# The GRU difference moved from VectorE to GpSimd in the round steps of a slot-attention and expert kernel

## The edit

In the steps 1 to STEPS - 3 (= 9) the operation `diff = h_t - nn` is issued by GpSimd, behind its low half `in_lo` and ahead of `w_lo`, instead of by VectorE behind `fac_hl`. It waits for the candidate (`n_act`) and for the scaled difference before it (`zd_ready`), which VectorE's own order guaranteed so far. One `memset` at the start raises `zd_ready` by one, and the other waits on it are raised to match. The differences of the last two steps were on GpSimd, or on VectorE for STEPS - 3 at `lo == STEPS - 2`, and stay there.

```diff
@@ gpsimd @@
+            def difference(s, b):
+
+                pool.wait_ge(n_act, s + 1)
+                pool.wait_ge(zd_ready, s + 1)
+                nc.gpsimd.tensor_tensor(diff[:], h_t[:, b, :], nn[:, b % 2, :], ALU.subtract).then_inc(diff_ready, 1)
+
             def body(k, b, lo):
...
                     if on(1, LAST):
                         pool.wait_ge(w_hi_ready, k)
                     low_half(k + 2, (b + 2) % B)
+                if on(1, STEPS - 3):
+                    difference(k - 1, (b - 1) % B)
                 if on(1, LAST):
 
                     part = bass.ds((k - 1) * WPART, WPART)
                     nc.gpsimd.tensor_tensor(w_lo[:, part], w_ffn[:, part], w_hi[:, part].bitcast(fp32),
...
-            def difference(s):
-
-                pool.wait_ge(n_act, s + 1)
-                pool.wait_ge(zd_ready, s)
-                b = s % B
-                nc.gpsimd.tensor_tensor(diff[:], h_t[:, b, :], nn[:, b % 2, :], ALU.subtract).then_inc(diff_ready, 1)
-
-            difference(STEPS - 2)
+            difference(STEPS - 2, (STEPS - 2) % B)
...
-                        difference(STEPS - 1)
+                        difference(STEPS - 1, (STEPS - 1) % B)
@@ scalar @@
                     if lo == STEPS - 1:
-                        act.wait_ge(zd_ready, k - 1)
+                        act.wait_ge(zd_ready, k)
@@ vector @@
             nc.vector.memset(ones[:], 1.0).then_inc(ones_ready, 1)
+            nc.vector.memset(zd[:, 0:1], 0.0).then_inc(zd_ready, 1)
...
             def new_slots(s, b):
-                dve.wait_ge(zd_ready, s + 1)
+                dve.wait_ge(zd_ready, s + 2)
...
                 if lo == STEPS - 2:
                     first_norm_variances()
-                elif on(1, STEPS - 3):
-                    difference(k - 1, (b - 1) % B)
                 if on(-2, STEPS - 2):
                     dve.wait_ge(fac_turned, k + 3)
```

## The computation

```python
def gru_cell(x, h, wih, whh, bih, bhh):
    gx = x @ wih.T + bih
    gh = h @ whh.T + bhh
    xr, xz, xn = jnp.split(gx, 3, axis=-1)
    hr, hz, hn = jnp.split(gh, 3, axis=-1)
    r = jax.nn.sigmoid(xr + hr)
    z = jax.nn.sigmoid(xz + hz)
    n = jnp.tanh(xn + r * hn)
    return (1.0 - z) * n + z * h          # = n + z * (h - n)
...
for _ in range(NUM_ITERS):                # 3
    sn = rmsnorm(slots, slot_norm_w)
    q_proj = sn @ Wq.T
    scores = jnp.einsum('bkd,bmd->bkm', q_proj, k_proj) * SCALE
    attn = jax.nn.softmax(scores, axis=-2)
    attn = attn / (jnp.sum(attn, axis=-1, keepdims=True) + EPS)
    updates = jnp.einsum('bkm,bmd->bkd', attn, v_proj)
    slots = gru_cell(updates, slots, gru_wih, gru_whh, gru_bih, gru_bhh)
...
h = _gelu(jnp.einsum('td,edf->tef', xt, Wu))
y = jnp.einsum('tef,efd->ted', h, Wd)
moe = jnp.einsum('ted,te->td', y, cw)
```

## Baseline

| what | value |
|---|---|
| median of 3 runs | 274.36 us (273.94 to 275.46) |
| the profiled execution, span | 272.7 us |
| PE busy | 251.3 us (92%) |
| DVE busy | 216.1 us (79%) |
| ACT busy | 168.3 us (62%) |
| POOL busy | 111.4 us (41%) |
| chain that ended last | PE 64%, DVE 25%, issue 6% |
| of it, DVE `fac_hl` (line 701) | 5% |

### One profiled run, no edit

One profiled execution on the slowest core, in us unless ns is written; L12 is line 12 of the kernel. 1 busy time (PEld: TensorE's weight loads), 2 busy tenths in 40 slices (PEclk: granted clock), 3 DMA queues, 4 the chain that ended last, 5 costly groups with the idle time before them and its releaser, 6 DMA issues.

```text
span 272.7 us, 3970 instructions
## 1 busy us (share of the span) xinstructions
PE 251.3 (92%) x1180; PEld 184.4 (68%) x1180; DVE 216.1 (79%) x496; ACT 168.3 (62%) x309; POOL 111.4 (41%) x95
## 2 busy tenths in 40 slices
PE   7779999999999999999899999999989999899993
PEld 5546777876678666876656766777656776566672
DVE  4787659898898989898999998967988679764452
ACT  2436556756675656775875567657666576666661
POOL 7454135523553245302116833264423544235540
PEclk9968799999999999999999999999999999999999
DMA  6930000000000000000000000010000100001001
GB/s 184 326 101 4 0 0 1 2 0 0 1 0 0 0 0 0 2 0 0 4 0 1 0 0 4 0 38 0 4 0 0 38 0 0 0 0 40 2 0 38
DMA packets 7934, 5.39 MB, mean 20 GB/s; under 512 B 435, under 2 KB 7407, under 8 KB 7919
## 3 DMA queue, kind: packets, MB, share of 16 engines
q1 hardware_dynamic: 6687, 4.62, 5.9%
q10 hardware_dynamic: 1232, 0.59, 0.8%
HBM read 4.16 MB, written 1.05 MB: 19 GB/s over the span
## 4 chain that ended last, share of the span: by engine, by line
PE 64%; DVE 25%; issue 6%; ACT 1%; DMA 1%; POOL 0%; DVEq 0%; ACTq 0%; POOLq 0%
PE bank L934 16%; PE bank L935 13%; PE bank L936 13%; DVE fac_hl L701 5%; DVE work L917 4%; PE bank L1012 4%; PE bank L1149 3%; PE bank L1027 3%; PE bank L1045 2%; PE bank L1053 2%; DVE xn_tok L567 2%; PE bank L966 1%; DMA x_tok<-in_x_dram 1%; PE bank L1037 1%; DVE zd L615 1%
## 5 line engine op out<-in xcount | busy, mean ns | idle before, releaser
L332 POOL TENSOR_TENSOR g_lo<-work,g_hi 128x512 fp32r<-128x512 f32 x40 | 52.4, 1314 | 75.1 <-ACT g_hi L487 74.8
L917 DVE TENSOR_TENSOR work<-work,bank 128x512 f32<-128x512 f32 x64 | 43.7, 683 | 22.1 <-ACT work L512 21.2
L512 ACT ACTIVATE work<-bank 128x512 f32<-128x512 f32 x72 | 42.3, 592 | 23.7 <-PE bank L936 17.9
L487 ACT ACTIVATE g_hi<-work 128x512 fp32r<-128x512 f32 x72 | 45.3, 629 | 17.0 <-DVE work L917 16.3
L284 POOL TENSOR_TENSOR fac<-stat,powers 128x4 f32<-128x4 f32 x12 | 14.2, 1182 | 52.5 <-DVE stat L670 52.5
L934 PE MATMUL bank<-g_lo,w_hi 128*128 128x512 f32 x72 | 31.9, 443 | 0.3 <-POOL g_lo L332 0.3
L934 PE MATMUL bank<-in_lo,w_hi 128*128 128x512 f32 (+1 forms) x72 | 30.0, 417 | 1.2 <-DVE work L917 1.1
L936 PE MATMUL bank<-g_hi,w_hi 128*128 128x512 f32 x72 | 28.5, 396 | 0.0
L936 PE MATMUL bank<-in_hi,w_hi 128*128 128x512 f32 (+1 forms) x72 | 28.5, 395 | 0.0
L935 PE MATMUL bank<-in_hi,w_lo 128*128 128x512 f32 (+1 forms) x72 | 28.4, 395 | 0.0
L935 PE MATMUL bank<-g_hi,w_lo 128*128 128x512 f32 x72 | 28.4, 395 | 0.0
(11 more groups left out here) (152 smaller groups left out, 574.5 us busy)
## 6 DMA issues: line engine op xcount, KB each, us to landing
x_tok<-in_x_dram SPq DMA_DIRECT2D x4, 256.0 KB, 6.1
w_ffn<-in_L_ffn_Wu_dram SPq DMA_DIRECT2D x1, 1024.0 KB, 7.6
out_dram<-h_t SPq DMA_DIRECT2D x4, 256.0 KB, 2.3
w_ffn<-in_L_ffn_W_dram SPq DMA_DIRECT2D x2, 128.0 KB, 7.7
gru_nat<-in_L_xattn_gru_wih_dram ACTq DMA_DIRECT2D x1, 192.0 KB, 5.6
gru_nat<-in_L_xattn_gru_whh_dram ACTq DMA_DIRECT2D x1, 192.0 KB, 6.2
ctx_tok<-in_ctx_dram SPq DMA_DIRECT2D x1, 154.0 KB
wk_nat<-in_L_xattn_Wk_dram ACTq DMA_DIRECT2D x1, 64.0 KB, 2.9
```

The costliest lines, as they stand in the source:

```text
L332: nc.gpsimd.tensor_tensor(g_lo[:, f % HLR, :], gc[:, f % GR, :], g_hi[:, f % HLR, :].bitcast(fp32), ALU.subtract).then_inc(g_lo_ready, 1)
L487: nc.scalar.activation(g_hi[:, f % HLR, :], src[:, f % GR, :], ACT.Copy).then_inc(g_hi_ready, 1)
L512: nc.scalar.activation(g[:, f % GR, :], UP[f % UPR][:], ACT.Gelu).then_inc(gelu_done, 1)
L917: nc.vector.tensor_tensor(gc[:, f % GR, :], g[:, f % GR, :], CB[e % 2][:], ALU.mult).then_inc(scaled, 1)
```

## On the chip

Slower: a run takes 9.3% more time than it did.

| | before | after |
|---|---|---|
| median | 274.91 us (4 runs, 273.94 to 279.01) | 300.21 us (4 runs, 298.46 to 300.81) |
| the profiled execution, span | 272.7 us | 299.1 us |
| mean granted clock of TensorE | 0.979 | 0.909 |

The ratio is 1.0927 (95% interval 1.0853 to 1.1): the change makes the kernel 9% slower.

A forecast was written before the change was run, and what follows sets the result against it. The prediction took TensorE to be full in the eight split-weight steps except for its 0.64 us wait for the factors. Adding 8 x 1.25 = 10 us and about 0.5 us (ninth step) gave about +10.5 us: 284.5 us, range 272.5 to 286.5.

The forecast's parts named there:

- the cast of the factors was on the path, held by GpSimd: Eight round steps: TensorE waits 0.64 us for factors; VectorE's cast takes 1.35 us instead of 0.17, ending behind GpSimd's w_lo.
- taking the difference off VectorE is worth next to nothing: Round steps: 0.69 us leaves VectorE, but lies behind fac_hl beside TensorE's transpose and scores; worth about nothing.
- the difference starts ahead of the cast: Round steps, GpSimd: difference starts at about 88.62, ahead of the cast at 88.70; margin under 0.1 us.
- the other outcome, with the cast first: Rival: difference starts just behind the cast, which takes 0.17 us; TensorE's 0.64 us wait goes in eight steps; about 269.5 us.
- the cast would sit out both operations: Round steps: cast waits for GpSimd's difference and w_lo, until about 91.3, 1.25 us later than now.
- one of the prediction's rivals: Round steps: cast slips in between difference and w_lo, gaining 0.1 us a step, for 273.5 us; no separate chance given.
- this costs 1.25 us a step: Eight round steps: the cast's later end all counts, as TensorE already waits there; 8 x 1.25 = 10 us.
- The ninth step and the tail: Ninth step has no w_lo; its free cast now meets a difference, for another 0.5 us or so.
- TensorE's wait costs its own length and no more: Eight round steps: TensorE already waits there, so the cast's 1.25 us delay all counts, 10 us; no clock term named.
- its rule: From start-up at 25.42: a small tensor_scalar outlasted in_lo and a memset on GpSimd (1.40 us), so the cast sits out both.

## Afterwards

### Why the prediction was right in its direction and wrong in its size

**The main cause.** The kernel became 25 us slower, in two parts above all. About 9 us are a longer stall: VectorE's two tiny operations on the normalisation factors wait for two GpSimd operations in a row, which at full clock lengthens each of eight round steps from 8.81 to 9.83 us (8.2 us), and a ninth step, with one GpSimd operation there, adds 0.6. About 15 us are TensorE's clock: with a pause of 1.66 us a step instead of 0.64 it fell to half speed in four stretches of the round steps. With eight spare matmuls in that pause, and nothing else altered, the clock stayed at 1.00 in all these steps, the stalls stayed, and the kernel took 285.3 us instead of 300.2. Another 1.4 us lies ahead of the first step in the profiled executions and is not explained.

**That the cast of the factors was on the path, held by GpSimd: right.** The prediction read this from the cast's 1.35 us, which ended 0.02 us behind `w_lo`. With `w_lo` left out of the kernel before, the cast took 0.17 us and the kernel 268.5 us. The Trainium skill, "SBUF — State Buffer", section "Who interferes with whom", says why: GpSimd's port is VectorE's second one, taken for a whole instruction, and a cast or tensor_scalar within SBUF may run in a mode that needs it. The trace agrees with 1.35 us in place of 0.17; that it is a port that holds the cast, no run here shows.

**That taking the difference off VectorE is worth next to nothing: right.** VectorE's busy time in a step is not what bounds it. At full clock TensorE is busy for 8.2 us of the step before and after, and the rest is its pause for the factors.

**That the difference starts ahead of the cast: right, by 0.07 us.** In the trace of the changed kernel the difference starts at 91.33 and the cast at 91.40, and in the other five steps whose pause came at full clock it leads by 0.07 to 0.09 us too. The prediction priced the other outcome, with the cast first, at 269.5 us. No run had the cast start ahead of both operations of GpSimd.

**That the cast would sit out both operations: wrong in the mechanism, near in the size.** The cast got through where the difference ended. That was the condition of one of the prediction's rivals, which priced it at 0.1 us gained a step and 273.5 us. This price was wrong as well, since it took the operation behind the cast to be free: it was the subtraction behind it that then met `w_lo` and took 1.32 us instead of 0.17. So the 1.25 us that the prediction charged to the cast came near what the pair cost, partly by luck. The prediction had not asked whether this two-input operation can be held at all; in the kernel before it never met a GpSimd operation. The same section of the Trainium skill has it that a VectorE instruction with two SBUF inputs contends with a GpSimd instruction that reads SBUF; the trace agrees, with 1.32 us in place of 0.17 beside `w_lo`. It also shows two operations that were spared. In a step at half clock the factors came late, into the middle of `w_lo`, which ran from 105.05 to 106.46:

```profile
105.05 1.41 POOL L300 TENSOR_TENSOR w_lo<-w_ffn,w_hi  x1
...
105.41 0.16 DVE L693 TENSOR_SCALAR stat<-bank 128x4 f32<-128x4 f32 x1 [2.42 <-PE bank L1027]
105.61 0.18 DVE L695 RECIPROCAL fac<-stat 128x4 f32<-128x4 f32 x1
105.89 0.59 DVE L703 CAST fac_hl<-fac 128x8 fp32r<-128x8 f32 x1
```

The operation that reads PSUM (0.16 us) and the reciprocal (0.18 us) went through beside `w_lo`; the cast waited until 106.48.

**That this costs 1.25 us a step: 1.02 were measured.** The subtraction and its hand-over, 90.26 - 90.05 = 0.21 us behind the cast in the kernel before, were swallowed by the wait for `w_lo`, and the sum had left them standing behind it. Eight steps cost 8.2 us instead of 10. The ninth step and the tail cost 0.6 us where 0.5 had been allowed: with `w_lo` left out of the changed kernel, which leaves its ninth step as it is and the clock at 1.00 in the round steps, they took 160.7 us against 160.1. With the clock held by spare matmuls they took 161.5 us, as the spare matmuls of the ninth step ran 0.8 us past the factors. The terms of the sum add up to 274.4 + 10.5 = 284.9 us, where 284.5 was said.

**That TensorE's wait costs its own length and no more: this is the step that failed.** The prediction added the longer pause to the step and took the matmuls at the speed of before. In the profiled execution the kernel before had kept a granted clock of 1.00 through its steps 1 to 9, with a pause of 0.64 us in each of the first eight. With 1.66 us it did not. The four stretches:

```profile
50.90:54.40 3.50, 3.50 (x13) 2.92 (x13) 2.16 (x5) 2.57 (x5) 0.00 (x0) 0.53 0.02 5
...
71.40:85.10 13.70, 13.70 (x43) 10.85 (x42) 6.59 (x18) 5.85 (x10) 5.08 (x4) 0.51 0.00 1
...
95.30:108.90 13.60, 13.60 (x44) 11.29 (x44) 6.29 (x17) 5.85 (x10) 5.07 (x4) 0.50 0.00 0
...
129.40:143.10 13.70, 13.70 (x44) 10.99 (x43) 5.66 (x17) 5.85 (x10) 3.92 (x3) 0.51 0.01 1
```

They come to 44.5 us. In each TensorE is busy for the whole length (third column), so the half clock is paid in full, less the pause that it hides. In a half-clock step the factors are ready before TensorE has got through its own matmuls, there is no pause, the clock returns to 1.00, and the pause comes back. The Trainium skill, "TensorE: Matmul & The Clock Gate", section "What's actually happening", puts it thus: "the default state is throttled, and activity releases the throttle". The trace agrees: the clock fell behind long pauses and came back while TensorE worked without one. Matmuls of 512 columns were 0.43 us apart at a granted clock of 0.50 and 0.23 us apart at 1.00. The kernel with the pause filled is the proof that the fall follows from TensorE's idleness, and gives its price in this kernel: 300.21 - 285.31 = 14.9 us, and some 0.8 more by the time that the spare matmuls of the ninth step cost. The prediction had put this term at nothing.

What stays open: the small tensor_scalar of the start-up from which the prediction drew its rule did wait for both GpSimd operations beside it (1.40 us), while the cast here went through between two. No run tells the two apart. It did not matter for the time, as the pair of factor operations waited for the pair on GpSimd either way.

### What to carry to other kernels

Moving work to an idle engine can hold the busy one. GpSimd was 41% busy, but the difference came at the one time in the step when VectorE had small operations on TensorE's path, and two 0.17 us operations cost 1.24 and 1.32 us. Before moving an operation to GpSimd, list which VectorE operations run beside its new place, which of them are casts, tensor_scalars or two-input operations within SBUF, and which of those TensorE waits for.

When a change lengthens a pause of TensorE that returns in every step, the sum needs a second term: what the matmuls cost if the clock halves. Here it was larger than the first (about 15 us against 9), and spare matmuls in the pause took it away. They cost at most 0.06 us in a step where they fitted into the pause, and 0.8 us in the one where they did not.

### What the runs showed of the hardware that was not expected

- A kernel can swing between two clocks by itself. Pauses of 1.66 us in steps of 9.83 us brought the clock from 1.00 to 0.50 after one or two such steps (once after three, with `w_lo` ahead of the difference); at 0.50 the pause closed, and 3.5 or some 13.7 us later the clock was back. Pauses of 0.64 us in steps of 8.81 us did not do it in the profiled execution, and neither did 0.51 in 8.68. Other runs of those two kernels had lower mean granted clocks than their profiled ones, down to 0.963 and 0.957 against 0.979, and took up to 279.19 and 282.28 us. No trace shows where in them the clock was low.
- An idle time in brackets understates what a pause of TensorE costs, since its matmuls overlap: 0.64 us in the row, 0.81 us gained per step when it was gone. What the distance between the starts of the matmuls on its two sides shrank by, from 1.03 to 0.24 us, came near it.
